# Last normalization into the residual buffer, token sums as products with ones on TensorE, normalizations shared two and two

### What is the reference?

```python
x = x + gnn1(layernorm(x), adj, nodemask, ...)
xn = layernorm(x)                       # (64, 128, 128); the stage of the change
logits = mean(xn, axis=1) @ Wr + br     # one row for each graph
...                                     # softmax, capacity, softmax, top 2
h = gelu(xn @ W1[e] + b1[e])
y = h @ W2[e] + b2[e]
x = x + layernorm(combine(y) + xn) * gamma + beta
```

### Which lines change?

Both engines write the normalized tiles straight into adjT, two tiles each instead of three and one, and the waits of the normalization on transposes and copies of earlier groups go. The transposes read adjT. The copy and the reduction on VectorE go; in their place TensorE multiplies each tile of adjT (as the weights) by a column of ones after the transposes of its group, into one column of PSUM bank 0, and VectorE copies the 64 columns to xsum at the end. TensorE's loop of the stage is unrolled.

```diff
@@ -241,7 +241,7 @@
         n4_act = count("n4_act")
         n4_dve = count("n4_dve")
         n4_turned = count("n4_turned", 2)
-        n4_kept = count("n4_kept", 2)
+        xsum_made = sem("xsum_made")
         n4h_saved = count("n4h_saved")
         n4l_saved = count("n4l_saved", 2)
         route_pe = sem("route_pe")
@@ -632,21 +632,23 @@
             sqrt(5)
             act.wait_ge(ln_ready, 5)
 
-            def n4_norm(g, p):
-                n4_turned.wait(act, g - 1)
-                n4_kept.wait(act, g - 1)
-                norm(XN[:, p, :], g, n4_act, (0, 1, 2))
+            def n4_norm(g):
+                for j in (0, 1):
+                    b = g * T + j
+                    ins = act.activation(tile(adjT, b), tile(X, b), ACT.Identity, bias=nmr[:, bass.ds(b, 1)],
+                                         scale=rstd[:, bass.ds(b, 1)])
+                ins.then_inc(n4_act.sem, 1)
 
             def n4_high(g, p):
                 n4_turned.wait(act, g + 1)
                 act.activation(tile(XTh, g, 1, GW), bank(6 + p), ACT.Copy).then_inc(n4h_saved.sem, 1)
 
-            n4_norm(0, 0)
+            n4_norm(0)
             with act.Fori(0, G // 2 - 1) as it:
                 for p in range(2):
-                    n4_norm(it * 2 + (p + 1), 1 - p)
+                    n4_norm(it * 2 + (p + 1))
                     n4_high(it * 2 + p, p)
-            n4_norm(G - 1, 1)
+            n4_norm(G - 1)
             n4_high(G - 2, 0)
             n4_high(G - 1, 1)
 
@@ -1023,31 +1025,28 @@
             finish_stats(5)
 
 
-            def n4_norm(g, p):
-                n4_turned.wait(dve, g - 1)
-                n4_kept.wait(dve, g - 1)
-                norm(g, p, n4_dve, (3,))
+            def n4_norm(g):
+                for j in (2, 3):
+                    b = g * T + j
+                    ins = dve.tensor_scalar(tile(adjT, b), tile(X, b), rstd[:, bass.ds(b, 1)], nmr[:, bass.ds(b, 1)],
+                                            ALU.mult, ALU.add)
+                ins.then_inc(n4_dve.sem, 1)
 
             def n4_low(g, p):
-                n4_act.wait(dve, g + 1)
-                n4_dve.wait(dve, g + 1)
-                dve.tensor_scalar(tile(adjT, g, 1, GW), XN[:, p, :], 1.0, None, ALU.mult).then_inc(n4_kept.sem, 1)
                 n4h_saved.wait(dve, g + 1)
-                dve.tensor_reduce(xsum[:, bass.ds(g * T, T)], bank(6 + p).rearrange("p (t n) -> p t n", t=T),
-                                  AX.X, ALU.add)
                 dve.tensor_tensor(tile(XTl, g, 1, GW), bank(6 + p), tile(XTh, g, 1, GW),
                                   ALU.subtract).then_inc(n4l_saved.sem, 1)
 
-            n4_norm(0, 0)
+            n4_norm(0)
             with dve.Fori(0, G // 2 - 1) as it:
                 for p in range(2):
-                    n4_norm(it * 2 + (p + 1), 1 - p)
+                    n4_norm(it * 2 + (p + 1))
                     n4_low(it * 2 + p, p)
-            n4_norm(G - 1, 1)
+            n4_norm(G - 1)
             n4_low(G - 2, 0)
             n4_low(G - 1, 1)
-            n4l_saved.wait(dve, G)
-            dve.sem_inc(route_dve, 1)
+            dve.wait_ge(xsum_made, 1)
+            dve.tensor_copy(xsum[:, :], bank(0)[:, 0:B]).then_inc(route_dve, 1)
 
 
             dve.wait_ge(late_loaded, LATE)
@@ -1442,15 +1441,18 @@
 
             last_read.wait(pe, G)
             u_saved.wait(pe, G)
-            with pe.Fori(0, G // 2) as it:
-                for p in range(2):
-                    g = it * 2 + p
-                    n4_act.wait(pe, g + 1)
-                    n4_dve.wait(pe, g + 1)
-                    n4l_saved.wait(pe, g - 1)
-                    for j in range(T):
-                        ins = pe.transpose(bank(6 + p)[:, j * N:(j + 1) * N], XN[:, p, j * D:(j + 1) * D], ident[:, :])
-                    ins.then_inc(n4_turned.sem, 1)
+            for g in range(G):
+                n4_act.wait(pe, g + 1)
+                n4_dve.wait(pe, g + 1)
+                n4l_saved.wait(pe, g - 1)
+                for j in range(T):
+                    ins = pe.transpose(bank(6 + g % 2)[:, j * N:(j + 1) * N], tile(adjT, g * T + j), ident[:, :])
+                ins.then_inc(n4_turned.sem, 1)
+                for j in range(T):
+                    b = g * T + j
+                    ins = pe.matmul(bank(0)[:, b:b + 1], tile(adjT, b), ones[:, 0:1], start=True, stop=True,
+                                    skip_group_check=True)
+            ins.then_inc(xsum_made, 1)
 
 
             pe.wait_ge(route_dve, 1)
```

### Where does the old version spend its time?

The page is one execution under the profiler, slowest core; times in us unless marked ns, Lnnn a source line. Parts: engine busy times, 40 slices in busy tenths (PEclk is TensorE's granted clock), DMA queues, the critical chain, the costliest instruction groups (busy, mean ns, idle before and its releaser), DMA issues.

```text
span 633.6 us, 16960 instructions
## 1 busy us (share of the span) xinstructions
PE 509.1 (80%) x4753; PEld 411.5 (65%) x4754; DVE 439.4 (69%) x1116; ACT 420.4 (66%) x798; POOL 294.9 (47%) x270
## 2 busy tenths in 40 slices
PE   0299585279999999999996999835449999999990
PEld 0299474046766776667664877623239999899990
DVE  3568778886777777777775599978844446556465
ACT  4299677256777777777778888538624467675764
POOL 4554367356777777777763466645601101111100
PEclk9999855599999999999998899955559999999996
DMA  8535400000000000000000000000000001101012
GB/s 241 145 101 144 131 2 1 0 2 2 1 0 0 0 0 0 0 0 0 0 1 2 2 0 0 1 1 0 0 0 3 1 0 34 33 17 50 0 52 83
DMA packets 26064, 16.54 MB, mean 26 GB/s; under 512 B 1602, under 2 KB 23986, under 8 KB 26034
## 3 DMA queue, kind: packets, MB, share of 16 engines
q1 hardware_dynamic: 25104, 15.88, 8.8%
q10 hardware_dynamic: 932, 0.33, 0.3%
HBM read 12.01 MB, written 4.19 MB: 26 GB/s over the span
## 4 chain that ended last, share of the span: by engine, by line
PE 65%; DVE 14%; issue 10%; ACT 5%; DMA 3%; DVEq 1%; POOL 1%; SPq 0%; ACTq 0%; POOLq 0%
PE PS L1202 30%; PE PS L1331 12%; PE PS L1498 4%; PE PS L1319 4%; PE PS L1229 3%; DMA X<-in_x 3%; DVE stats L747 2%; PE PS L1269 2%; PE PS L1237 2%; DVE frac L981 1%; ACT XN L453 1%; PE PS L1452 1%; PE PS L1209 1%; DVE XN L763 1%; ACT adjT L676 1%
## 5 line engine op out<-in xcount | busy, mean ns | idle before, releaser
L384 POOL TENSOR_TENSOR hl<-ZT,hh 128x512 f16<-128x512 f32 x128 | 148.8, 1164 | 75.2 <-ACT hh L563 74.1
L557 ACT ACTIVATE adj_in<-PS,cols 128x512 f32<-128x512 f32 x128 | 88.1, 689 | 59.2 <-PE PS L1202 59.0
L882 DVE TENSOR_TENSOR ZT<-PS,adj_in 128x512 f32<-128x512 f32 x128 | 88.2, 689 | 51.6 <-POOL hl L384 42.1
L1331 PE MATMUL PS<-w2h,hh 128*128 128x128 f16 x512 | 94.2, 222 | 1.3 <-POOL hl L384 1.3
L1331 PE MATMUL PS<-w2l,hh 128*128 128x128 f16 x512 | 94.1, 221 | 0.0
L1331 PE MATMUL PS<-w2h,hl 128*128 128x128 f16 x512 | 94.1, 221 | 0.0
L453 ACT ACTIVATE XN<-X,nmr,rstd 128x128 f32 (+1 forms) x188 | 78.6, 484 | 8.0 <-DVE adjT L1034 4.8
L563 ACT ACTIVATE hh<-ZT 128x512 f16<-128x512 f32 x128 | 79.5, 621 | 4.6 <-DVE ZT L882 4.0
L665 ACT ACTIVATE adj_in<-PS 128x512 f32<-128x512 f32 x64 | 38.2, 597 | 61.6 <-PE PS L1202 61.6
L1202 PE MATMUL PS<-raw,hT 128*128 x512 | 67.9, 276 | 1.1 <-issue 1.1
L419 POOL COPY hh<-XTh 128x512 f16 x16 | 9.9, 622 | 124.1 <-PE PS L1202 124.1
(11 more groups left out here) (250 smaller groups left out, 1291.1 us busy)
## 6 DMA issues: line engine op xcount, KB each, us to landing
adj_in<-in_adj SPq DMA_DIRECT2D x16, 256.0 KB, 2.9
out_dram<-X SPq DMA_DIRECT2D x16, 256.0 KB, 2.3
raw<-in_L_ffn_w SPq DMA_DIRECT2D x2, 512.0 KB, 5.1
raw<-in_L_ffn_W SPq DMA_DIRECT2D x1, 1024.0 KB, 8.6
X<-in_x SPq DMA_DIRECT2D x1, 768.0 KB, 6.6
X<-in_x SPq DMA_DIRECT2D x1, 256.0 KB, 2.7
g0w<-in_L_gnn_weight ACTq DMA_DIRECT2D x1, 64.0 KB, 4.7
g0b<-in_L_gnn_bias ACTq DMA_DIRECT2D x1, 64.0 KB, 6.1
```

Source lines behind the costliest of these rows:

```text
L384: g_.tensor_tensor(hl[:, k % 4, :], hc32[:, k % 2, :], hh[:, k % 4, :], ALU.subtract).then_inc(hl_ready.sem, 1)
L557: act.activation(h32[:, k % 2, :], bank(k % 2), ACT.Gelu, bias=cols[:, B + E + k % E:B + E + k % E + 1], scale=1.0 / WS).then_inc(gelu_don ...
L882: dve.tensor_tensor(hc32[:, k % 2, :], bank(2 + k % 2), h32[:, k % 2, :], ALU.mult).then_inc(hc_ready.sem, 1)
L1331: ins = pe.matmul(o, a[:, k % 4, s], c[:, w], start=(k == 0 and j == 0 and i == 0), stop=False, skip_group_check=True)
```

### How long did it take before?

| what | value |
|---|---|
| measured time, median of 3 | 635.01 us |
| span of the profiled execution | 633.6 us |
| busy over the span: PE, DVE, ACT, POOL | 80%, 69%, 66%, 47% |
| first normalization of the stage starts | 420.87 us |
| last XTl of the stage starts, and takes | 455.79 us, 0.67 us |
| product of the sums with the router's weights starts (L1458) | 456.57 us |
| one normalized tile on ACT (L453), on DVE (L763), mean | 483 ns, 336 ns |
| XTh on ACT (L642), XTl on DVE (L1038), mean | 576 ns, 679 ns |
| copy to adjT (L1034), node sums (L1036), both DVE, mean | 418 ns, 686 ns |

### Faster or slower?

The kernel now needs 0.93% more time.

The changed kernel takes 641.3 us (median of 4 runs, 640.97 to 642.62) against 635.55 us for the kernel before (4 runs, 634.86 to 636.17): a ratio of 1.0093, 95% interval 1.0076 to 1.011. It is slower by 5.8 us. The profiled execution of the changed kernel was its slowest run, 642.62 us, with a span of 640.8 us.

What follows compares the result with a forecast made beforehand. VectorE set the pace before; after the change TensorE would, at half clock, with 2.72 us a group against 2.09. 635.0 us plus 10.1 for 16 groups, less about 0.8 at the stage's ends, gave 644.3 us, range 637 to 649.

Steps and rivals of the forecast that it cites:

- VectorE set the pace before, and its relief does not count: Stage from 420.87 to 456.57 us: VectorE, busy 6.99 of 8 us, paced it; relieved, TensorE needs 2.72 us a group.
- The time of one group after: TensorE in the changed stage: transposes 0.88 us plus four products 1.84 us, 2.72 us a group against 2.09.
- What the ends of the stage give back: The shorter start and end of the changed stage give back about 0.8 us.
- The clock does not rise: TensorE's granted clock in the changed stage stays 0.50 without gaps, as in the second normalization, busy 3.60 of 4 us.
- the strongest way to a gain: Full clock granted in the stage: about 1.6 us a group, some 8 us less, kernel 627 us; faster by over 0.2%: 0.20.

### Why was the prediction right, with one term too large?

**The main cause.** The kernel became slower because the products with ones make TensorE the engine that sets the pace, at the half clock. Each of the 64 products loads a full 128x128 fp32 tile as weights, in two instructions, to produce one column. Four of them take 1.50 us and the four transposes 0.96 us, 2.46 us a group, where a group took 2.09 us before. With the change complete but the reduction put back on VectorE the kernel took 633.3 us (635.7 for the kernel before beside it). With the sums alone moved to TensorE it took 641.3 us, the median time of the whole change. So the products are the loss, and the other parts (direct writes, sharing, unrolled loop) are worth a gain of about 2.4 us that they hide.

**VectorE set the pace before, and its relief does not count.** The second half is right: VectorE fell from 6.99 to 3.67 us busy of 8, and the stage still grew from 35.7 to 40.8 us. The first half was said too simply. VectorE was the busiest engine, but the chain of waits of the kernel before goes through three engines in each two groups (start us, us, what):

```profile
430.38 1.10 PE PS L1452 x4
...
431.69 0.48 ACT XN L453
432.17 0.49 ACT XTh L642
...
434.12 0.35 DVE XN L763
...
434.56 1.10 PE PS L1452 x4
```

TensorE's transposes (L1452) hold 1.10 us of each 4.18, ScalarE's normalization and XTh 0.97 us, and only what follows is VectorE's. The forecast took the 2.09 us a group as measured, so its sum did not suffer. It fits this loop that with the direct writes and the new sharing, but the reduction left on VectorE, the pace fell only to 1.94 us a group.

**The time of one group after.** The forecast was 2.72 us: 0.88 us of transposes and four products of 0.46 us, both taken from the distance between the starts of instructions. It measured 2.45 in one group and 2.46 on average. Timeline of TensorE in the kernel after (start us, us, instruction; L1449 are the transposes, L1453 the products):

```profile
425.66 1.09 PE L1449 MATMUL PS<-ident,adjT 128*128 128x128 f32 x4
...
426.55 1.71 PE L1453 MATMUL PS<-ones,adjT 128*128 128x1 f32 x8
...
428.11 1.09 PE L1449 MATMUL PS<-ident,adjT 128*128 128x128 f32 x4
```

By the same measure the transposes take 0.89 us (425.66 to 426.55), as forecast, and the four products 1.56 us (426.55 to 428.11), 0.39 us each instead of 0.46. (The chain of waits parts the same 2.45 us at the ends of the instructions, into 0.96 and 1.50.) So the term that was mis-sized is the product. Its price was twice the 0.23 us between two such products in an early stretch at the full clock (us, busy of PE, PEld, DVE, ACT, POOL, granted clock, DMA):

```profile
50.00:74.00 24.00, 19.98 (x167) 18.93 (x166) 19.59 (x63) 18.28 (x45) 8.90 (x7) 1.00 0.61 170
```

With 26 other products put ahead of the stage, its first groups ran at the full clock, and there four products in a row took 0.79 us, 0.20 us each; at the half clock the same measure gives 1.50 us, 1.9 times as much. So the one distance of 0.23 us was too long a sample, and the factor of two a little too high. Over 16 groups the forecast had 10.1 us more and the trace has 16 x 0.37, 5.9 us. This 4.2 us too much is what put the forecast of 9.3 us more above the 5.8 us measured; the last stage, below, gave 0.8 us back that the forecast did not have. The time, 641.3 us, lies in the range of 637 to 649.

**What the ends of the stage give back.** The forecast was 0.8 us, for which it gave no row. The stage grew by 5.1 us where the groups give 5.9, so 0.8 us it is.

**The last stage was taken as unchanged.** In the profiled executions it took 164.8 us after and 163.9 before, which with the 5.1 us of the stage is about the 5.8 us measured. The 0.8 us lie in its first microseconds. The first row of eight products of line L1202 (L1201 after) took 0.87 us before and 1.42 us after (start us, us, what):

```profile
473.81 0.87 PE PS L1202 x8
```

```profile
480.48 1.42 PE PS L1201 x8
```

Before, the granted clock was 1.00 from 473.66 to 474.66 us, 4 us behind the stage's start; after, it was still 0.50 from 480.03 to 481.03 us, the same 4 us behind its start, with TensorE busy in every microsecond of both. From its start to its first row of 17 such instructions the stage took 5.46 us before and 6.30 after, and what is left is 158.5 us in both. The profiles of four variants (the reduction put back, the sums alone moved, only the last group's sums, the gap ahead of the stage filled) have 5.87 to 6.26 us there and about 158.5 us behind it. So in these profiles the clock rose later in the last stage than in the kernel before, with the products or without them. What decides when it rises is not shown, and there is one profile of each kernel.

**The clock does not rise.** Right, and the strongest way to a gain hung on it. The evidence was the second normalization, where TensorE was busy 3.60 of 4 us with transposes and products of few columns and had 0.50. In the stage after it was busy 8.00 of 8 us and had 0.50. The Trainium skill ("TensorE: Matmul & The Clock Gate", Part 4: PE-mode transpose) states of transposes that "HAM K=8/8 doesn't engage for transpose-mode", HAM being the block that grants the clock; this trace agrees for transposes with one-column products among them. With 26 products of 512 columns ahead of the stage the full clock was there for three groups and then fell to 0.50 again, and the kernel took 640.6 us.

**What a full clock would have brought.** The forecast put it at 1.6 us a group for VectorE and ScalarE with their hand-offs, 627 us in all. No run had the full clock through the stage, so this stays open. With all sums but those of the last group left out, which takes TensorE's load away and leaves it at 0.50, the pace was 1.85 us a group and the kernel took 632.0 us. So at the half clock even free sums would have brought some 3.7 us: the hand-offs between the engines are a floor that adding up each engine's busy time does not show. The transposes are part of that loop, 1.10 us in each 3.69 us of two groups, and at the full clock four of them took 0.44 to 0.63 us. An estimate from these numbers is 1.5 to 1.6 us a group at the full clock, if nothing else holds the groups back, which does not speak against the forecast.

### What carries over to other kernels?

A matmul with one moving column is not a cheap reduction: it still loads the whole tile as weights, twice for fp32, and took 0.375 us here where the transpose of a tile took 0.24. That the load makes the price is read from weight loads that are busy all the time; no run changed the number of columns. Set this price against the time that TensorE has left in that stage, at the clock that the stage is granted. Before work is moved to an engine with idle time, add it up per group: here 2.09 less 0.96 us, 1.13 us, were free and 1.50 us came. And look in the trace for the granted clock in a stage with the same kind of work: an engine that the profile shows as fully busy may still be at half clock.

### What was not expected of the hardware?

Back-to-back fp32 weight loads of 128x128 with one-column products took 1.50 us for eight at the clock of 0.50, 188 ns each, and 0.79 us, 99 ns each, at 1.00 (by the chains of waits). The Trainium skill ("TensorE: Matmul & The Clock Gate", LDWEIGHTS (loading the stationary operand)) gives a load as its columns divided by 1.2, in ns: 107 ns for 128. That is near the pace at the full clock and does not agree with that at half; the measurement decides.

TensorE can be recorded as busy in every microsecond of over 30 us, with the granted clock at 0.50 throughout (426 to 462 us of the kernel after).

Where VectorE's tensor_scalar of fp32 tiles met GpSimd's addition in time, two took 0.94 to 0.99 us instead of 0.60. In the run with all sums but the last group's left out GpSimd's addition ran from 434.85 to 436.11 us. VectorE's first tile ran from 435.45 to 436.19 us, 0.74 us instead of the usual 0.34, and its second began at 436.12 and took 0.33. The addition then waits for the next pair in turn, and the two together make a circle of about 1.85 us, the pace of that run. That this circle sets the pace is read from the coincidence of the times; no run took the addition away, and the chain of waits of that run, which gives the same 1.85 us, goes from the transposes to XTh, XTl and VectorE's pair and does not name GpSimd. The Trainium skill ("SBUF — State Buffer", Who interferes with whom) states that tensor_scalar can enter a mode that shares a port pair with GpSimd, and that the one that comes second is blocked to the end of the other's instruction. The trace agrees with that in these times.
